# Selected keys by four column groups and transposes, router steps at other windows, the next x quantised among the experts

## The diff under test

The projected selected keys (KS) were 12 products with 128 x 128 weights and 32 columns. Now selT is the stationary operand: KQ makes 4 products of 384 columns, each into its own 32 output rows; ScalarE copies that (cKQ), and KS is three transposes of it. SELT stays in window (0, 0), KQ and VS stand in (0, 1), KS in (0, 2). Router steps (R5 to R18) and steps of the next x's layer norm (F3 to F12) move to other windows; F13 (normalise) to F19 (end of quantising) leave the windows for VectorE's expert part, and the two sets of transposes of the next x (XN, XQ) go to the end. The loops over the experts are written out.

```
--- before.py
+++ after.py
@@ -97,10 +97,10 @@
 }
 
 EXTRA = {
-    "pe": {(0, 0): "SELT KS VS", (3, 3): "XN"},
-    "dve": {(0, 0): "cSELT cVS gate", (1, 0): "R5", (1, 2): "R9", (1, 3): "R10", (2, 0): "R14", (2, 1): "R15", (2, 2): "R17",
-            (2, 3): "R18", (2, 4): "F3", (3, 0): "F8", (3, 1): "F11 F12", (3, 2): "F13 F14", (3, 3): "F15 F16 F17", (3, 4): "F18 F19"},
-    "act": {(0, 0): "cKS", (1, 1): "pexp", (1, 4): "wexp", (3, 3): "cXN"},
+    "pe": {(0, 0): "SELT", (0, 1): "KQ VS", (0, 2): "KS"},
+    "dve": {(0, 0): "cSELT gate", (0, 2): "cVS", (1, 0): "R5", (2, 0): "R9 R10", (3, 0): "R14", (3, 1): "R15",
+            (3, 2): "F3 R17", (3, 3): "R18 F8 F11 F12"},
+    "act": {(0, 1): "cKQ", (0, 2): "cKS", (1, 1): "pexp", (2, 1): "wexp"},
     "pool": {(0, 0): "ropeS"},
 }
 START = {
@@ -110,9 +110,9 @@
     "pool": "ropeK ropeR",
 }
 END = {
-    "pe": "PV- REP1 REP0 AV2- PROJ XQ",
+    "pe": "PV- REP1 REP0 AV2- XN PROJ XQ",
     "dve": "rec mREP1 mREP0 cAV2- cPROJ",
-    "act": "cf cPV- cXQ",
+    "act": "cf cPV- cXN cXQ",
     "pool": "mix",
 }
 BY_WINDOW = "S PV cPV".split() + [k + str(r) for k in "METC" for r in range(GH)]
@@ -141,9 +141,10 @@
         for u in range(NW):
             out[g, u] = list(keys(ORDER[engine][u], g, u))
             out[g, u] += [(x, g) for x in EXTRA[engine].get((g, u), "").split()]
-    out["end"] = list(keys(END[engine].replace("XQ", ""), NG, 0))
-    if "XQ" in END[engine]:
-        out["end"].append(("cXQ" if engine == "act" else "XQ", NG - 1))
+    out["end"] = list(keys(END[engine], NG, 0))
+    for x in END[engine].split():
+        if x in ("XN", "XQ", "cXN", "cXQ"):
+            out["end"].insert(END[engine].split().index(x), (x, NG - 1))
     return out
 
 
@@ -319,6 +320,7 @@
         turn_q = kw_all[:, 1, 0:2, :]
         raw_r = lambda x: q1(1, x)
         ks_raw = hq[:, 2 * S:2 * S + 3 * P].rearrange("p (x n) -> p x n", x=3)
+        ks_tok = hq[:, 0:3 * P].rearrange("p (x n) -> p x n", x=3)
         ks_blk = sb("ks_blk", [P, 3 * NG, GH, KEEP])
         vs_blk = sb("vs_blk", [P, NG, GH * VH])
         p2 = sb("p2", [P, 512])
@@ -997,6 +999,7 @@
                 last = OPS["dve"]["end"]
                 assert [k[0] for k in last] == ["rec", "mREP1", "mREP0", "cAV2", "cPROJ"], last
                 weights(NG - 1, b)
+                front(13, b + 1, fr)
                 fuses(0, 0)
                 for key in last[1:4]:
                     copies(key, b, st, None)
@@ -1004,11 +1007,11 @@
                 copies(last[4], b, st, None)
                 dve.wait_ge(*read(("PROJ", NG - 1), b))
                 add_expert(0, 0)
-                with dve.Fori(1, E // 2) as e2:
-                    fuses(e2 * 2, 0)
-                    add_expert(e2 * 2 - 1, 1)
-                    fuses(e2 * 2 + 1, 1)
-                    add_expert(e2 * 2, 0)
+                for e in range(2, E):
+                    fuses(e, e % 2)
+                    add_expert(e - 1, 1 - e % 2)
+                    for i in {2: (14, 15), 3: (16,), 4: (17, 18), 5: (19,)}.get(e, ()):
+                        front(i, b + 1, fr)
                 add_expert(E - 1, 1)
 
 
@@ -1068,6 +1071,8 @@
                     ins = act.activation(xnT[:, :], ps, ACT.Copy)
                 elif kind == "cCT":
                     ins = act.activation(cT[:, :], ps, ACT.Copy)
+                elif kind == "cKQ":
+                    ins = act.activation(ks_tok, ps[:, 0:3 * P].rearrange("p (x n) -> p x n", x=3), ACT.Copy)
                 elif kind == "cKS":
                     ins = act.activation(ks_raw, ps[:, 0:3 * P].rearrange("p (x n) -> p x n", x=3), ACT.Copy)
                 elif kind == "cXN":
@@ -1187,14 +1192,14 @@
                         act.activation(esg[:, f, :], bank[f][:, :], ACT.Silu).then_inc(s["esg_done"], 1)
 
                 last = OPS["act"]["end"]
-                assert [k[0] for k in last] == ["cf", "cPV", "cXQ"], last
+                assert [k[0] for k in last] == ["cf", "cPV", "cXN", "cXQ"], last
                 weights(NG - 1, b)
                 silu(0)
                 copies(last[1], b)
-                silu(1)
                 copies(last[2], b)
-                with act.Fori(2, E) as e:
+                for e in range(1, E):
                     silu(e)
+                copies(last[3], b)
             act.wait_ge(s["x_in"], 16 * (B + 1))
 
 
@@ -1237,8 +1242,8 @@
                     after = after + [(f"T{r}", g, key[2]) for r in range(GH)] + [("V3" if key[2] < 2 else "V1", g)]
                 elif kind == "AV2":
                     after = after + [("TP2", g), ("VS", 0)]
-                elif kind in ("SELT", "KS"):
-                    after = after + [("RANK" if kind == "SELT" else "SELT", 0)]
+                elif kind in ("SELT", "KQ", "KS"):
+                    after = after + [({"SELT": "RANK", "KQ": "SELT", "KS": "KQ"}[kind], 0)]
                 for w in reads(after, b):
                     pe.wait_ge(*w)
                 heads = slice(g * GH, (g + 1) * GH)
@@ -1287,11 +1292,13 @@
                 elif kind == "SELT":
                     for tt in range(TT):
                         ins = mm(ps[:, 0:KEEP], xn[:, tt, :], onehot[:, tt, :], tt == 0, tt == TT - 1)
+                elif kind == "KQ":
+                    for n in range(NG):
+                        ins = mm(ps[n * KEEP:(n + 1) * KEEP, 0:3 * P], selT[:, 0, :],
+                                 wselk[:, :, n * GH:(n + 1) * GH, :].rearrange("p x h n -> p x (h n)"))
                 elif kind == "KS":
                     for x in range(3):
-                        for n in range(NG):
-                            at = (x * NG + n) * KEEP
-                            ins = mm(ps[:, at:at + KEEP], flat(wselk[:, x, n * GH:(n + 1) * GH, :]), selT[:, 0, :])
+                        ins = pe.transpose(ps[:, tile(x)], ks_tok[:, x, :], ident)
                 elif kind == "VS":
                     ins = mm(ps[:, :], flat(selT[:, :, :]), wselv[:, :])
                 elif kind == "S2":
@@ -1485,19 +1492,17 @@
 
                 last = OPS["pe"]["end"]
                 gate_up(0, 0)
-                for key in last[:4]:
+                for key in last[:5]:
                     fills(key, b)
                 gate_up(1, 1)
-                for key in last[4:]:
-                    fills(key, b)
-                for w in reads(last, b):
+                fills(last[5], b)
+                for w in reads(last[:6], b):
                     pe.wait_ge(*w)
-                down(0, 0)
-                with pe.Fori(1, E // 2) as e2:
-                    gate_up(e2 * 2, 0)
-                    down(e2 * 2 - 1, 1)
-                    gate_up(e2 * 2 + 1, 1)
-                    down(e2 * 2, 0)
+                for e in range(1, E):
+                    down(e - 1, 1 - e % 2)
+                    if e < E - 1:
+                        gate_up(e + 1, 1 - e % 2)
+                fills(last[6], b)
                 down(E - 1, 1)
```

## The computation

```
# layer 0, feed-forward: x normalised, quantised in blocks of 16, then three products
q = _GRID[idx] * jnp.sign(xn) * scale
# layer 1, attention, selected branch
_, idx = jax.lax.top_k(scores, KEEP)                      # KEEP = 32
sel = jnp.take_along_axis(x, jnp.sort(idx, axis=1)[:, :, None], axis=1)
ks = (sel @ w_selk).reshape(B, KEEP, N_HEAD, NOPE + ROPE_D)   # 16 heads, 32 + 64
vs = (sel @ w_selv)
ks = concat([ks[..., :NOPE], _rope(ks[..., NOPE:], cos, sin)])
a2 = _attn(q, ks, vs, causal=False)
# layer 1, feed-forward
probs = softmax(x @ kernel_router); weights, indices = top_k(probs, 2)
out = sum over 8 experts of weight * (silu(x @ gating) * (x @ up)) @ down
```

## Where the time went without the edit

| | |
|---|---|
| median of 3 runs | 1333.3 us |
| the profiled execution's own time | 1332.37 us, span 1330.6 us |
| TensorE busy | 1137.1 us (85%) |
| VectorE, ScalarE, GpSimd busy | 871.4 (65%), 602.2 (45%), 365.1 us (27%) |
| chain that ended last, by engine | PE 59%, issue 20%, DVE 18%, POOL 2%, ACT 1% |
| of it the two comparisons of the router (L824, L825) | 1% and 1% |
| mean granted TensorE clock | 0.919 of full speed |
| wait before the first down product of the experts (third batch) | 1.06 us, for the copy of the transposed quantised x |

### Profiler output for the unedited kernel

One profiled execution on the slowest core, in us unless ns is written; L12 is line 12 of the kernel. 1 busy time (PEld: TensorE's weight loads), 2 busy tenths in 40 slices (PEclk: granted clock), 3 DMA queues, 4 the chain that ended last, 5 costly groups with the idle time before them and its releaser, 6 DMA issues.

```text
span 1330.6 us, 29798 instructions
## 1 busy us (share of the span) xinstructions
PE 1137.1 (85%) x10369; PEld 760.9 (57%) x10369; DVE 871.4 (65%) x1970; ACT 602.2 (45%) x1700; POOL 365.1 (27%) x289
## 2 busy tenths in 40 slices
PE   3668999988957999988977699998896689999888
PEld 2335666765623676566543366766564346676655
DVE  6774668765477466886456747777746656687764
ACT  2523655553342356555235255555523426554541
POOL 2342353200034434320002462240002334423000
PEclk9777999999986799999997799989997869998999
DMA  8500000001200000000110000000021000000001
GB/s 130 116 0 9 1 2 2 2 2 37 69 1 8 1 2 2 2 1 2 56 50 1 8 2 1 2 2 1 10 64 34 1 8 2 2 2 1 2 21 60
DMA packets 45307, 24.02 MB, mean 18 GB/s; under 512 B 20704, under 2 KB 43560, under 8 KB 45136
## 3 DMA queue, kind: packets, MB, share of 16 engines
q1 hardware_dynamic: 40880, 20.31, 6.5%
q10 hardware_dynamic: 4272, 1.70, 0.5%
HBM read 20.93 MB, written 1.40 MB: 17 GB/s over the span
## 4 chain that ended last, share of the span: by engine, by line
PE 59%; issue 20%; DVE 18%; POOL 2%; ACT 1%; DVEq 1%; DMA 0%; SPq 0%; POOLq 0%; ACTq 0%
PE bank L1204 48%; PE bank L1251 8%; DVE arena L898 2%; DVE probT L703 2%; DVE rk L824 1%; PE bank L1312 1%; DVE nmax L771 1%; DVE rk L825 1%; POOL og L555 1%; POOL og L553 1%; DVE kmask L881 1%; DVE qs L587 1%; DVE rs L619 0%; PE bank L1306 0%; DVE rs L618 0%
## 5 line engine op out<-in xcount | busy, mean ns | idle before, releaser
L1086 ACT ACTIVATE prob<-bank,nmax 128x128 f32<-128x128 f32 (+3 forms) x512 | 263.4, 529 | 115.7 <-DVE nmax L771 67.3
L1204 PE MATMUL bank<-arena 32*128 32x384 f32 (+3 forms) x3328 | 273.1, 467 | 39.8 <-DVE arena L898 32.6
L771 DVE TENSOR_REDUCE nmax<-bank 128x1 f32<-128x128 f32 (+2 forms) x384 | 171.9, 505 | 110.1 <-PE bank L1204 108.1
L1204 PEld LDWEIGHTS bank<-arena 32*128 32x128 f32 x3328 | 156.5, 196 | 134.9 <-issue 54.7
L1251 PE MATMUL bank<-cst,prob 128*128 128x128 f32 x1280 | 179.2, 281 | 23.8 <-ACT prob L1086 19.0
L1042 ACT ACTIVATE probT<-bank 128x512 f32<-128x512 f32 x176 | 101.8, 599 | 171.4 <-PE bank L1251 171.4
L1251 PEld LDWEIGHTS bank<-cst,prob 128*128 128x128 f32 x1280 | 145.2, 143 | 55.1 <-ACT prob L1086 40.5
L553 POOL TENSOR_TENSOR og<-og 128x512 f32<-128x512 f32 x16 | 20.3, 1266 | 440.6 <-DVE og L729 266.0
L1204 PE MATMUL bank<-xnT,wexp 128*128 128x512 f32 x256 | 115.6, 594 | 0.5
L703 DVE COPY probT<-bank 128x512 f32<-128x512 f32 x144 | 95.8, 684 | 17.7 <-PE bank L1251 17.7
L1204 PE MATMUL bank<-probT,arena 128*32 128x128 f32 x2560 | 92.2, 288 | 16.6 <-DVE probT L703 16.6
(11 more groups left out here) (267 smaller groups left out, 1754.9 us busy)
## 6 DMA issues: line engine op xcount, KB each, us to landing
wexp<-L_ffn_kernel_gating_EDF SPq DMA_DIRECT2D x32, 128.0 KB, 2.2
wexp<-L_ffn_kernel_up_EDF SPq DMA_DIRECT2D x32, 128.0 KB, 2.2
wexp<-L_ffn_kernel_down_EFD SPq DMA_DIRECT2D x32, 128.0 KB, 2.1
bias<-ext_dram SPq DMA_DIRECT2D x8, 256.0 KB, 10.8
xs<-x_next ACTq DMA_DIRECT2D x4, 256.0 KB, 2.7
out<-x SPq DMA_DIRECT2D x4, 256.0 KB, 3.5
wwink<-L_attn_w_wink SPq DMA_DIRECT2D x3, 256.0 KB, 4.8
wselk<-L_attn_w_selk SPq DMA_DIRECT2D x3, 256.0 KB, 4.7
```

What stands on the lines that cost most here:

```text
L771: ins = dve.tensor_reduce(nmax[:, r, k:k + 1], bank[r][:, c0:c0 + w], AX_X, ALU.max, negate=True)
L1086: ins = act.activation(prob[:, r, c0:c0 + w], bank[r][:, c0:c0 + w], ACT.Exp, bias=nmax[:, r, k:k + 1], accum_out=sums[:, g % 2, a, q, r:r ...
L1204: return pe.matmul(out, l, r, start=start, stop=stop, skip_group_check=True)
```

## On the chip

The kernel now needs 1.1% more time.

The change makes the kernel slower: 1347.35 us (median of 4 runs, 1344.8 to 1350.1) against 1332.88 us, ratio 1.0111 with a 95% interval of 1.0089 to 1.0133. The four runs lie near 1345 and near 1350 us; the profiled execution is one of the upper two (1350.1 us), its span is 1348.4 us.

What follows compares the result with a forecast made beforehand. TensorE was taken to set the pace, except in attention windows whose maxima or transposes come late from VectorE or Pool. 3 us lost against 4 saved per batch, four batches: about 4 us less, 1329 us, range 1313 to 1344.

Steps and rivals of the forecast that it cites:

- the 3 us per batch put on the keys: Attention, group 0: the moved selected keys, with late block matrix and bank waits, lose 3 us per batch.
- The start of the second window's scores: Group 0: without the selected keys ahead, these scores start 3.5 to 7 us earlier.
- The fear that these scores would run at the low clock: Second window's scores: TensorE still has the low clock there, so the some 7 us gain counts as 3.5 to 7.
- About 2.4 us for values, key products and transposes: Selected keys' new places: this work comes back later, about 2.4 us by an estimate at the full clock.
- Bank waits of 1 to 3 us: Selected keys: bank waits ahead of the two new entries add 1 to 3 us.
- a wait of 2 to 4 us for Pool: Selected scores: Pool's block matrix is ready near 797.5, so TensorE waits 2 to 4 us.
- The strongest way to the other side: Selected-key chain costs 6 us per batch with the low clock, giving about 1341 us; no separate chance given.
- The router, 3 us for the eight comparisons and 1 us for the rest: Router: comparisons moved to group 3, where Pool does little, save 3 us per batch; other steps about 1 us more.
- The experts, 1.06 us saved: Expert phase: the 1.06 us wait for the copy is saved.
- 1 us for the router's last step (R18) and the layer norm ahead of the last maxima: Last attention window: these steps now precede the maxima, which costs about 1 us.
- The quantising: Expert phase: quantising fits VectorE's gaps there; no separate size given.

## Review

### Why the prediction was wrong

The forecast was 1329 us, a little faster; measured were 1347.35 us. The main cause: the new products of the selected keys, their values and their transposes stand at the ends of the second and third window of group 0, where they or the work behind them wait for PSUM banks, and where Pool gets the keys too late for the scores that need them. This costs 7.0 us per batch, since TensorE waits 7.07 us more (1.83, 0.90 and 1.45 us for PSUM banks, 2.89 us for Pool) and works at the low clock after three of the four waits. With the same products and transposes all in the first window the kernel took 1306.24 us; with the keys made as before and all else changed, 1327.54 us; with the new keys alone on the kernel before, 1362.97 us.

The step that failed is the 3 us per batch put on the keys: it measured 7.0. Two more terms were missing: the way from the last scores to the output, forecast to come out even, lost 2.4 us per batch, and the batch's start, of which nothing had been said, lost 2.0.

- *The start of the second window's scores, 3.5 to 7 us earlier.* Right, and above the range: each window's scores end with a small mask product, and the gap from the first of these to the second fell from 14.54 to 6.71 us in the third batch. The fear that these scores would run at the low clock did not come true; they took 2.88 us in the third batch, at the full clock, where before they took 3.43.
- *About 2.4 us for values, key products and transposes, counted at the full clock.* Too small: they took 2.07, 1.51 and 0.55 us, in all 4.13, because the clock fell ahead of the first two. At the full clock the estimate was right: there values and key products take 1.02 and 0.85 us, which with 0.55 makes 2.4.
- *Bank waits of 1 to 3 us and a wait of 2 to 4 us for Pool.* The mechanism was right. The bank waits came to 4.18 us (three entries, where two had been counted), the wait for Pool to 2.89.
- *In sum 3 us per batch lost on the keys.* This is the step that failed; the term measured 7.0 us. Its mechanism was right and its size was not. It left out what a wait costs beyond itself: three pieces of old work behind the waits took 2.07, 1.73 and 4.54 us instead of 1.02, 1.08 and 2.84, which is 3.40 us. Waits 7.07, new work 4.13 and this 3.40 make 14.6 us; the three long gaps grew by 14.85, less the 7.83 gained at the start. The strongest way to the other side had been named as this chain with the low clock, at 6 us per batch and 1341 us: the right story, given too little.
- *The router, 3 us for the eight comparisons and 1 us for the rest.* Right for the comparisons, and too small: moved to where Pool rests, all eight take 0.21 or 0.22 us, where before five took about 1.29 us, and the gap behind them fell by 4.96 us. More went than the comparisons' own time: TensorE's wait behind them fell from 2.02 to 0.70 us, and the low clock behind that wait went too (the next product 1.12 us instead of 2.07). The other router steps gave no 1 us that the gaps show. A second gap, in group 3, fell by 2.82 us because a slow part of the layer norm (F8) no longer stands ahead of the maxima there; the forecast had not counted that. The Trainium skill, page "SBUF — State Buffer", section "Who interferes with whom", says that a VectorE instruction with two inputs in SBUF contends with a GpSimd instruction that reads SBUF. The trace agrees: the same instruction took about 1.29 us beside Pool's work and 0.22 us without it, and the three short ones before began when no Pool instruction was running.
- *The experts, 1.06 us saved against 1 us for the router's last step (R18) and the layer norm ahead of the last maxima.* Wrong: the stretch from the last mask to the store grew by 2.40 us. The maxima came 1.44 us later against the mask, TensorE then waited 3.91 us instead of 2.47, its clock fell (mean 0.57 from 957 to 965 us, before 1.00), and the first expert's products began 11.00 us after the mask and not 7.21; 1.4 us of these 3.8 came back later. No run moved these steps alone, so this cause is read from the trace; with the new keys alone on the kernel before, the stretch stayed at 58.24 us, so the keys are not it. The 1.06 us wait for a copy only changed its cause: the first down product now waits 1.14 us for VectorE's sum of the projections. The quantising did fit among the experts: they follow each other every 5.22 us before and after.
- *Nothing had been said of the start of the batch*, which lost 1.7 us in the second batch, 2.0 in the third and 5.0 in the fourth. TensorE stands idle at the loop's end for 1.94 to 3.04 us (before 1.68 to 2.20), and the first products then take 2.37 to 2.71 us instead of 1.45. The written-out loops alone are not the reason: with the same loops and the keys in the first window the idle time is 1.46 to 1.73 us and the products take 1.45. What sets the idle time was not settled.

So in the third batch the gains were larger than forecast (7.8 us where 4 had been counted), and were more than eaten up by 7.0 us on the keys, 2.4 at the end and 2.0 at the start: +3.6 us. The keys' loss and the gains were both forecast too small by nearly the same, 4.0 and 3.8 us. That these errors cancel is luck; what is left of the miss, 4.4 us per batch, lies at the end and the start.

### What to carry to other kernels

Work taken off the head of a pipeline is not free at its new place: ask of each moved entry which buffer it takes, whose reading sets that buffer free, and who waits for its result, and give the slow consumer (here Pool's 6.2 us) its input well ahead of the first use. Price a TensorE wait together with the work behind it, since that may run at half the clock. And measure the parts of a bundled change one by one: here one part, with nothing but its place changed, moved the kernel by 41 us (1347.35 against 1306.24).

### What the runs showed of the hardware

TensorE's granted clock fell around short waits: after 1.83 us of idle time, with a stretch at the full clock before it (mean 1.00 from 774.4 to 781.5 us), the values' product took 2.07 us, twice the 1.02 us that the same shape takes at the full level; after a wait of 0.90 us another product of that shape took 2.07 us too. The length of the wait alone did not decide it: after 1.45 us in the same stretch, and after 2.47 us in the last window of the kernel before, the clock was full (mean 1.00), and a wait of 2.07 us in group 3 was followed by the full clock in one kernel and by the low clock in another. Where the 2.89 us wait for Pool was removed, the selected scores went from 4.54 back to 2.84 us with no other edit to them.

The four products in four column groups, 384 columns each, took 0.85 us together at the full clock (first batch of the kernel with all keys in the first window) and 1.51 us at the low clock (granted 0.50, its third batch). The twelve products that they replace took 5.33 us at the low clock (granted 0.50, the kernel with the old keys and the rest changed), and 4.65 us in the third batch of the kernel before, where the mean clock was 0.59.
